# Turning the weighted sums in fewer, wider matmuls, and another order of work within a step

### What is the reference?

```python
# attention, layers 1 to 3 (slope 0.2, 0.2, 0.01)
e = leaky_relu(s[:, None] + t[None, :])
attention = softmax(where(adj > 0, e, -big), axis=1)
x = layernorm(x + elu(attention @ values))          # layer 1 adds x inside elu, too
# layer 4
agg = einsum('ji,jd->id', adj, x)
x = layernorm(x + relu(agg @ U.T / adj.sum(axis=0)[:, None]))
```

### Which lines change?

- `turn` takes all 128 rows of the stored sums as one stationary tile and turns both groups at once: two tiles in each of its two calls, in place of four half tiles.
- In a step TensorE issues the mask two steps ahead before the turns and other fills, not behind them.
- In layer 1 the even scores go to ScalarE and the odd ones to VectorE, and the bytes the other way round; ScalarE makes its bytes ahead of its copies of fills. VectorE's finishing pieces are put in even steps.
- In the last strip of layer 3 the first two scores go to ScalarE.
- `h_sum` goes; its place is part of `e_o`.

```diff
@@ -69,8 +69,8 @@
     def by_relu(k):
         L, s, u = k // KT, k % KT // TS, k % TS
         if L == LAYERS - 1 and s == NS - 1:
-            return False
-        return u % 2 == 1 if L == 0 else u % 8 not in (2, 5, 7)
+            return u < 2
+        return u % 2 == 0 if L == 0 else u % 8 not in (2, 5, 7)
 
     relus_to, maxes_to = [], []
     for k in range(LAYERS * KT):
@@ -79,7 +79,7 @@
 
 
     def by_vector(n):
-        return n >= EARLY0 and n % 2 == 1
+        return n >= EARLY0 and n % 2 == 0
 
     bytes_a, bytes_v = [], []
     for n in range(KT):
@@ -219,7 +219,7 @@
         sel_col = sb("sel_col", [P, 4], F32)
         sum_at = sb("sum_at", [P, PARTS], F32)
         ones = sb("ones", [P, P], F32)
-        turn_w = sb("turn_w", [P, 2, FA], F32)
+        turn_w = sb("turn_w", [P, 2, 2, FA], F32)
         lin_w = sb("lin_w", [P, FA], F32)
         wa_rows = sb("wa_rows", [P, LAYERS, 2, F], F32)
         s_col = sb("s_col", [P, 2, NB], F32)
@@ -240,7 +240,6 @@
         scale = sb("scale", [P, LAYERS], F32)
         unscale = sb("unscale", [P, LAYERS], F32)
         t_top = sb("t_top", [P, 2 * LAYERS], F32)
-        h_sum = sb("h_sum", [P, F], F32)
         half = sb("half", [P, SB], F32)
 
         x_aug = h_mem[:, :].rearrange("p (b f) -> p b f", f=F)
@@ -281,6 +280,10 @@
         flat = banks[:, :, :].rearrange("p k n -> p (k n)")
         misc = banks[:, 7, :]
         misc_b = misc.bitcast(BF16)
+        turned = misc[:, 0:4 * FA].rearrange("p (b h f) -> p h b f", b=2, h=2)
+
+        def turned_to(i):
+            return acc_sb[:, :, :].rearrange("p (h b) f -> p h b f", h=2)[:, :, 2 * i:2 * i + 2, :]
 
         def z(k):
             i = k % 2 if k < KT else (k - KT) % 3
...
@@ -543,9 +545,7 @@
 
             def copy_turned(name, S, h):
                 act.wait_ge(fill_done, fill_no[(name, S, h)] + 1)
-                act.activation(acc_sb[:, SB // 2 * h:SB // 2 * h + SB // 2, :],
-                               misc[:, 0:SB // 2 * FA].rearrange("p (b f) -> p b f", b=SB // 2), ACT.Copy)\
-                   .then_inc(fill_copied, 1)
+                act.activation(turned_to(h), turned, ACT.Copy).then_inc(fill_copied, 1)
 
             def copy_acc(S, early=False):
                 act.wait_ge(pv_done, TS * S + SPLIT if early else TS * (S + 1))
@@ -639,6 +639,8 @@
                             copy_acc(S, True)
                         if k + LEAD < KT * LAYERS and by_relu(k + LEAD):
                             relu(k + LEAD)
+                        if L == 0 and k + EARLY0 < SB * CH and not by_vector(k + EARLY0):
+                            to_bytes(k + EARLY0)
                         if S > 0:
                             if u - 1 in TURN_AT and not two_part(S - 1):
                                 copy_turned("turn", S - 1, TURN_AT.index(u - 1))
@@ -666,9 +668,6 @@
                                 copy_r2(version(S + 1, True), r2_at.index(u - 1))
                         if two_part(S) and u - 1 == EARLY_TURN_AT[0]:
                             copy_turned("early turn", S, 0)
-                        if L == 0 and k + EARLY0 < SB * CH and not by_vector(k + EARLY0):
-                            to_bytes(k + EARLY0)
-
             S = NS * LAYERS
             copy_acc(S - 1)
             for h in range(2):
@@ -725,7 +724,9 @@
             dve.tensor_copy(wa_rows[:, :, :, :], misc[:, 0:6 * F].rearrange("p (l k f) -> p l k f", l=3, k=2))\
                .then_inc(wa_rows_done, 1)
             dve.wait_ge(fold_ps_done, 1)
-            dve.tensor_copy(turn_w[:, :, 0:F], misc[:, F:3 * F].rearrange("p (l f) -> p l f", l=2))
+            for h in range(2):
+                part = slice(F * h, F * h + F)
+                dve.tensor_copy(turn_w[part, :, h, 0:F], misc[part, F:3 * F].rearrange("p (l f) -> p l f", l=2))
             dve.tensor_copy(lin_w[:, 0:F], misc[:, 0:F]).then_inc(fold_done, 1)
 
             dve.wait_ge(wa_rows_done, 1)
@@ -824,7 +825,7 @@
                 return dve.tensor_scalar(at_col[:, L % 2, blocks], t, a, None, ALU.mult)
 
             def split_sums(L):
-                hs = h_sum[:, :]
+                hs = e_o[:, 1, :]
                 dve.wait_ge(fill_done, fill_no[("hsum", L)] + 1)
                 dve.tensor_reduce(hs, misc.rearrange("p (b f) -> p f b", b=SB), AX_X, ALU.add).then_inc(fill_copied, 1)
                 dve.wait_ge(fill_copied, fill_no[("hsum", L)] + 1)
@@ -907,7 +908,11 @@
                     if i == 11:
                         dve.tensor_reduce(t_col[:, (L + 1) % 2, blocks], o, AX_X, ALU.add).then_inc(st_done, 1)
 
-            FINISH_AT = (6, 7, 9, 12, 14, 15, 20, 23, 25, 26, 28, 30)
+            def finish_at(L):
+                if L == 0:
+                    return (6, 8, 10, 12, 14, 16, 18, 22, 24, 26, 28, 30)
+                return (6, 7, 9, 12, 14, 15, 20, 23, 25, 26, 28, 30)
+
 
             def rescale_sums(S):
                 dve.wait_ge(fill_copied, fill_no[("early turn", S, 1)] + 1)
@@ -915,10 +920,8 @@
                 then(dve.tensor_tensor(acc_sb[:, :, :], acc_sb[:, :, :], wide(e_small[:, 7, :], FA), ALU.mult))
 
             def add_turned(S, h):
-                part = acc_sb[:, SB // 2 * h:SB // 2 * h + SB // 2, :]
                 dve.wait_ge(fill_done, fill_no[("turn", S, h)] + 1)
-                dve.tensor_tensor(part, misc[:, 0:SB // 2 * FA].rearrange("p (b f) -> p b f", b=SB // 2), part, ALU.add)\
-                   .then_inc(fill_copied, 1)
+                dve.tensor_tensor(turned_to(h), turned, turned_to(h), ALU.add).then_inc(fill_copied, 1)
 
             def split(s, i):
                 blocks = slice(SB * s, SB * s + SB)
@@ -966,8 +969,8 @@
                                 rescale_sums(S - 1)
                             if u - 1 in TURN_AT:
                                 add_turned(S - 1, TURN_AT.index(u - 1))
-                        if S > 0 and u in FINISH_AT:
-                            finish_rows(S - 1, FINISH_AT.index(u))
+                        if S > 0 and u in finish_at(L):
+                            finish_rows(S - 1, finish_at(L).index(u))
                         if two_part(S):
                             if u == COLUMNS_AT:
                                 dve.wait_ge(st_done, S)
@@ -1150,14 +1153,14 @@
                 next_fill((name, S, h))
                 pe.wait_ge(acc_copied, version(S, name == "early turn") + 1)
                 L = S // NS
-                part = slice(F * h, F * h + F)
-                for b in range(SB // 2):
-                    into = misc[:, FA * b:FA * b + FA]
+                for i in range(2):
+                    b, into = 2 * h + i, misc[:, 2 * FA * i:2 * FA * i + 2 * FA]
                     if L == 0:
-                        pe.matmul(into[:, 0:F], acc_t[part, P * b:P * b + P], ident[part, part], start=True, stop=True)
-                        last = pe.matmul(into[:, F:FA], den_t[:, P * b:P * b + P], den_at[:, h:h + 1], start=True, stop=True)
+                        two = into.rearrange("p (h f) -> p h f", h=2)
+                        pe.matmul(two[:, :, 0:F], acc_t[:, P * b:P * b + P], ident[:, :], start=True, stop=True)
+                        last = pe.matmul(two[:, :, F], den_t[:, P * b:P * b + P], den_at[:, :], start=True, stop=True)
                     else:
-                        last = pe.matmul(into, acc_t[part, P * b:P * b + P], turn_w[part, L - 1, :], start=True, stop=True)
+                        last = pe.matmul(into, acc_t[:, P * b:P * b + P], turn_w[:, L - 1, :, :], start=True, stop=True)
                 last.then_inc(fill_done, 1)
 
             def mask(k):
@@ -1224,6 +1227,10 @@
                             clear(range(4, 6))
                         fresh = u == 0 or two_part(S) and u == SPLIT
                         if not fresh:
+                            add(k)
+                        if k + LEAD < KT * LAYERS:
+                            mask(k + LEAD)
+                        if fresh:
                             add(k)
                         if S > 0 and u in TURN_AT:
                             turn("turn", S - 1, TURN_AT.index(u))
@@ -1257,11 +1264,6 @@
                                 r2_fill(version(S + 1, True), r2_at.index(u))
                         if two_part(S) and u in EARLY_TURN_AT:
                             turn("early turn", S, EARLY_TURN_AT.index(u))
-                        if k + LEAD < KT * LAYERS:
-                            mask(k + LEAD)
-                        if fresh:
-                            add(k)
-
             S = NS * LAYERS
             for h in range(2):
                 turn("turn", S - 1, h)
```

More of the change, by code:

```diff
@@ L370, in build @@
         LOADS_IN = 16 * (3 * LAYERS + 1)
-        CONSTS = 10
+        CONSTS = 11
         @block.sync
@@ L435, in _ @@
                 pool.memset(fold[:, F * side:F * side + F], 0.0).then_inc(fold_step, 1)
-            pool.memset(turn_w[:, :, F:FA], 0.0).then_inc(fold_step, 1)
+            pool.memset(turn_w[:, :, :, :], 0.0).then_inc(fold_step, 1)
```

(5 more changed lines are left out.)

### Where does the old version spend its time?

One profiled execution on the slowest core, in us unless ns is written; L12 is line 12 of the kernel. 1 busy time (PEld: TensorE's weight loads), 2 busy tenths in 40 slices (PEclk: granted clock), 3 DMA queues, 4 the chain that ended last, 5 costly groups with the idle time before them and its releaser, 6 DMA issues.

```text
span 3698.1 us, 62965 instructions
## 1 busy us (share of the span) xinstructions
PE 3456.0 (93%) x24650; PEld 1477.5 (40%) x24650; DVE 3243.3 (88%) x5052; ACT 3186.3 (86%) x3223; POOL 188.7 (5%) x158
## 2 busy tenths in 40 slices
PE   3299999999999999999999999999999999999997
PEld 3133333333333333344434443333344434444776
DVE  4898988989898698999999997998999899978887
ACT  5698988889898887899999999998999999986765
POOL 0000000000000000000000000100000000000332
PEclk9599999999999999999999999999999999999998
DMA  9887878778787511111122111111211122123663
GB/s 313 308 300 245 285 240 278 259 249 287 248 282 247 182 58 58 58 69 69 69 78 72 69 69 69 69 59 59 78 69 69 69 80 69 69 74 111 249 228 102
DMA packets 124137, 547.29 MB, mean 148 GB/s; under 512 B 21440, under 2 KB 25536, under 8 KB 91072
## 3 DMA queue, kind: packets, MB, share of 16 engines
q1 hardware_dynamic: 121776, 541.18, 42.3%
q10 hardware_dynamic: 2064, 2.10, 0.3%
HBM read 474.02 MB, written 69.21 MB: 147 GB/s over the span
## 4 chain that ended last, share of the span: by engine, by line
PE 61%; DVE 15%; issue 11%; ACT 9%; DMA 3%; SPq 1%; POOL 0%; DVEq 0%; ACTq 0%; POOLq 0%
PE banks L1194 27%; PE banks L1181 15%; DVE scrap L780 7%; PE banks L1295 6%; PE banks L1171 5%; ACT prob L609 4%; PE banks L1202 4%; DMA ring<-in_adj 3%; DVE banks L856 3%; ACT banks L598 2%; ACT ring L512 1%; DVE ring L939 1%; ACT rows L517 1%; PE banks L1160 1%; PE banks L1157 1%
## 5 line engine op out<-in xcount | busy, mean ns | idle before, releaser
L780 DVE CUSTOM_DVE_ANT_0 scrap<-ring,t_row 128x1024 int8<-128x1024 int8 x1536 | 1816.9, 1220 | 43.7 <-ACT ring L512 31.0
L1194 PE MATMUL banks<-prob,h_mem 128*64 128x512 f32 x6144 | 1679.0, 626 | 17.9 <-ACT prob L609 13.3
L856 DVE SCALAR_TENSOR_TENSOR banks<-rows,nb_col 128x1024 f32<-128x1024 f32 x680 | 876.4, 1291 | 290.3 <-ACT prob L609 210.1
L609 ACT ACTIVATE prob<-banks,at_col 128x1024 f32<-128x1024 f32 x856 | 952.4, 1113 | 192.2 <-PE banks L1181 178.7
L1181 PE MATMUL banks<-big_diag,ring 128*128 128x128 bf16 x12288 | 963.7, 222 | 61.1 <-DVE banks L856 60.1
L1181 PEld LDWEIGHTS banks<-big_diag,ring 128*128 128x128 fp8e4 x12288 | 699.1, 98 | 752.0 <-issue 450.8
L598 ACT ACTIVATE banks<-rows,tb_col 128x1024 f32<-128x1024 f32 x856 | 955.6, 1116 | 8.4
L609 ACT ACTIVATE prob<-banks,t_col 128x1024 f32<-128x1024 f32 x680 | 751.3, 1105 | 52.5 <-PE banks L1181 52.1
L1194 PEld LDWEIGHTS banks<-prob,h_mem 128*64 128x64 f32 x6144 | 308.7, 136 | 205.8 <-ACT prob L609 45.2
L512 ACT ACTIVATE ring<-ring 128x1024 int8<-128x1024 int32 x292 | 306.0, 1048 | 72.8 <-DMA ring<-in_adj 72.5
L1171 PE MATMUL banks<-rows_sb,sel 3*128 3x512 bf16 x1712 | 348.5, 388 | 0.0
(11 more groups left out here) (169 smaller groups left out, 1072.4 us busy)
## 6 DMA issues: line engine op xcount, KB each, us to landing
ring<-in_adj SPq DMA_DIRECT2D x512, 512.0 KB, 4.5
ring<-mask_bytes SPq DMA_DIRECT2D x192, 1024.0 KB, 4.8
mask_bytes<-ring SPq DMA_DIRECT2D x64, 1024.0 KB, 6.5
out_x<-x_cur SPq DMA_DIRECT2D x8, 256.0 KB, 3.8
prob<-in_L_gnn_a SPq DMA_DIRECT2D x6, 0.2 KB, 7.8
prob<-in_L_gnn_W SPq DMA_DIRECT2D x3, 16.0 KB, 7.7
x_cur<-in_x ACTq DMA_DIRECT2D x1, 0.2 KB, 13.4
prob<-in_L_gnn_U SPq DMA_DIRECT2D x1, 16.0 KB, 7.1
```

Source lines behind the costliest of these rows:

```text
L609: act.activation(prob[:, k % PROBS, :], z(k), ACT.Exp, bias=shift[:, lp, jb:jb + 1]).then_inc(exp_done, 1)
L780: dve.tensor_tensor_reduce(scrap[:, no % 2, :], chunk(g)[:, b, :], t_row[:, W * c:W * c + W], 1.0, -3.0e38, ALU.add, ALU.max, part_max[:, ...
L856: dve.scalar_tensor_tensor(out=z(k), in0=rows[:, S % 2, 0, :], scalar=nb_col[:, lp, jb:jb + 1], in1=rows[:, v % 2, 1, :], op0=ALU.max, op1 ...
L1194: last = pe.matmul(banks[F * h:F * h + F, 6, :], x_aug[:, jb, :], prob[:, k % PROBS, BANK * h:BANK * h + BANK], start=fresh, stop=False, s ...
```

### How long did it take before?

| what | value |
|---|---|
| median of three runs | 3692.09 us |
| profiled execution | 3699.99 us, span 3698.1 us |
| busy, TensorE / VectorE / ScalarE | 3456.0 (93%) / 3243.3 (88%) / 3186.3 us (86%) |
| two steps of layer 1, 600.27 to 604.71 us in the timeline | 4.44 us; idle of VectorE and ScalarE in them 0.26 and 0.20 us |
| granted TensorE clock, 555 to 740 us (layer 1) | 0.96 |
| granted TensorE clock, 1850 to 2220 us (layer 2) | 1.00 |
| chain that ended last, by engine | PE 61%, DVE 15%, issue 11%, ACT 9% |

### What happened to the run time?

New time over old: 0.9882, so faster.

The changed kernel takes 3645.02 us (median of four runs, 3643.44 to 3646.01) against 3687.34 us for the kernel before (four runs, the three ahead of the change and one beside it, 3682.36 to 3696.89). The ratio is 0.9882 with a 95% interval of 0.9858 to 0.9906: 1.2% faster, 42 us.

What follows compares the result with a forecast made beforehand. TensorE was taken to set the pace in layer 1, with the surplus around its turns. Savings of 22, 7, 20 and perhaps 5 us sum to 54 us; predicted 3640 us, range 3590 to 3685.

Steps and rivals of the forecast that it cites:

- TensorE sets the pace of layer 1, and the surplus sits around the turns: Layer 1: two steps take 4.44 us without gaps, 5.0 on average; about 18 us a strip extra, a few steps in.
- A turn of layer 1 gets 1.4 us shorter, 22 us in all: Layer 1 turns, 3.4 us each: half the instructions, twice as wide, take about 60% of the time; 16 turns, 22 us.
- Turns of layers 2 and 3 give 7 us: Turns there cost 1.1 us; 0.4 us saved in each; 7 us counted, as ScalarE and VectorE are nearly as full.
- the 14 us of all 36: Layers 2 and 3: 0.4 us saved in each of 36 turns, 14 us, of which 7 were counted.
- TensorE falls to half speed in a turn, and wide turns give half of the 40 us back: Layer 1: granted clock 0.96 loses some 40 us; denser, shorter turns should give back half, 20 us.
- The 20 us of the forecast: Layer 1: clock gain expected from denser, shorter turns, half of some 40 us of lost speed.
- Masks ahead of fills, and bytes ahead of copies, free 5 us: Order within a step, TensorE's masks and ScalarE's bytes: putting them ahead frees perhaps 5 us more.
- its way to end slower: ScalarE waits for fills behind a 0.55 us mask, delaying exponentials, clock still falling: about 3715 us; chance of slower 0.08.
- half of 130 us: Ten fills in 24 strips behind masks are 130 us; the slower case has half of that holding up the exponentials.
- The exchange of even and odd leaves each sum as it was: Even/odd exchange: moves load between steps but leaves each two-step sum unchanged; no gain counted.
- the 49 counted for them: Wide turns: 22 us from layer 1 turns, 7 from layers 2 and 3, 20 from the clock.

### Why the prediction came out as it did

The forecast was 3640 us, 52 us under the three runs it started from; measured was 3645.02 us, 42 us under the kernel before. The main cause of the gain is the turn itself: with the wide turns alone, and everything else as before, the kernel took 3633.21 us against 3691.94, ratio 0.9843; with everything but the wide turns it took 3697.20 us, no gain. The forecast named this cause; it mis-sized its terms and had one of them with the wrong sign.

- **TensorE sets the pace of layer 1, and the surplus sits around the turns.** It held. Two steady steps take 4.44 us before and after, and a strip of layer 1 went from 159.7 to 153.1 us in the full change, to 152.5 with the wide turns alone (profiled executions).
- **A turn of layer 1 gets 1.4 us shorter, 22 us in all.** Under-sized: its busy time went from 3.4 to 1.45 us, 1.95 us in 16 turns, or 31 us (in the timeline, from 2.9 to 0.9 us). Half the instructions, each twice as wide, took 43% of the time and not 60%, as each costs about as much as a narrow one: 308 ns on average for 128 columns of the features against 298 ns for 64, and 210 against 275 for the counts. Issuing the wide turns three times over in layer 1, which makes them 2.8 us long again, cost 25 us (3658.34 against 3633.21; by the ratios, 0.9924 against 0.9843, 30 us).
- **Weight loads.** Loading a wide tile, 128 rows x 128 columns, took 192 ns in the changed kernel, and loading a narrow one, 64 rows x 128 columns, 185 ns in the kernel before, so a tile of both row groups loads for the price of one. The Trainium skill, "TensorE: Matmul & The Clock Gate", section "LDWEIGHTS (loading the stationary operand)", says that the time of a load goes with its columns and not with its rows; the trace agrees.
- **Turns of layers 2 and 3 give 7 us.** Under-sized as well: between the first strip finished in layer 2 and the last of layer 3 the kernel with the wide turns alone took 1908.6 us and the kernel before 1921.9, 13 us. The saving of a turn was forecast well, 0.4 us, and measured (35.3 - 21.3) / 32 = 0.44 us; what missed is the half taken off the 14 us of all 36.
- **TensorE falls to half speed in a turn, and wide turns give half of the 40 us back.** It held in the main. Before, the granted clock over the 23 us around a strip's two turns was 0.70 in five strips of seven; with the wide turns it was 1.00, also when they were issued three times over and so took as long as the narrow ones. So it was their shape, not their being shorter, that kept the clock up. The narrow shape alone does not settle it: in the kernel before, 13 of 14 narrow turns of layer 1 were followed by a fall, with everything changed but the turns 6 of 14, and why is open. The kernel with the tripled turns is 0.9924 of the one before, 28 us; 13 of these are layers 2 and 3, and the 15 left are put down to the clock. In the profiled executions it is more, 3.8 us in each strip, or 30 us for eight; that of the kernel before, at 3699.99 us, was a long one. The 20 us of the forecast lie between.
- **Masks ahead of fills, and bytes ahead of copies, free 5 us.** This is the step that failed: the order costs 19 us. The full change without it took 3626.28 us, with it 3645.02; put into the kernel before alone it made that one slower too, 3707.53 against 3691.94 us. A mask of 0.55 us now stands ahead of every fill, so the rows of the next strip reach VectorE 0.55 us later (its wait for them grew from 43.2 to 50.3 us over 13 strips), and at the hand-over from layer 1 to layer 2 ScalarE waits 15 us for fills instead of 2, in a stretch that is 6 us longer; the hand-over from layer 2 to layer 3 is 6 us longer as well. The forecast had this very mechanism as its way to end slower, at half of 130 us, and left it out of the likeliest case; the loss came to a seventh of 130. (With half of the 130 lost and nothing back from the clock, its own terms add up to some 3723 us, not 3715.) Most of the loss falls where only the mask's place can act. Between the profiled executions of the full change and of the one without the order it is 6.0 us at the finishing step in the last strip of layer 1 (1281.72 and 1275.75 us), from which strip on there are no bytes left to make, and 21.9 us at the last one of layer 3 (3352.18 and 3330.33 us). Put into the kernel before alone, the order made the stretch from that step in layer 1 to the finishing step in the last strip but one of layer 3 longer by 18.5 us (1892.36 against 1873.83 us). The bytes' place was not tried by itself.
- **The exchange of even and odd leaves each sum as it was.** It held as far as the runs can tell: alone it gave 0.9990 of the time before (0.9977 to 1.0004), and beside the wide turns 0.9835 with it and 0.9843 without, with intervals that overlap.

The terms as measured: 30 us from the turns' length, 28 from their shape and from layers 2 and 3, about 6 from the exchange if that is anything, less 19 for the order. That is 45 us, against 42 measured between the medians. That the total came near the forecast is in part luck: the wide turns gave 9 us more than the 49 counted for them and the exchange perhaps 6, while the order took 19 us where 5 were to come back.

### What carries over to other kernels?

A term in a sum that says "this also frees a little" needs its own row: ask who waits for the work that is moved back, as well as who waited for what is moved ahead. Put small results that other engines must still copy ahead of bulk work that has slack: here the masks ran two steps ahead, and the fills were waited for, the first score of each strip by 0.55 us more. And where small matmuls come in pairs on separate row groups, one tile of both groups is worth trying: here it halved the instructions at nearly the same time for each (308 against 298 ns), and the clock stayed up behind it.

### What did the runs show of the hardware?

- TensorE fell to half speed while it was busy without a gap. The lines are from the timeline of the kernel before (start us, us):

```profile
639.28 0.43 PE L1157 MATMUL banks<-ident,e_x 64*128 64x64 f32 x2
639.64 0.56 PE L1158 MATMUL banks<-den_at,e_o 128*128 128x1 f32 x2
640.13 0.61 PE L1171 MATMUL banks<-rows_sb,sel 3*128 3x512 bf16 x2
640.67 1.03 PE L1181 MATMUL banks<-big_diag,ring 128*128 128x128 bf16 x8
641.63 1.98 PE L1194 MATMUL banks<-prob,h_mem 128*64 128x512 f32 x4
```

  The turn began at 637.25 us at full speed, its last piece was slow already (0.56 us at 639.64, against 0.38 for its fellows), and the four passes of the sums then took 1.98 us instead of 1.08. The granted clock was 1.00 from 637 to 639 us and 0.50 from 641 to 646; it came back near 646.5 us and fell again at the end of the second turn. What ran before each of these two falls were matmuls of 64 rows x 64 columns and of 128 rows with one column. Tiles of 128 rows with 128 and 2 columns, for as long a time, were followed by no fall in any of 14 turns. The Trainium skill states two levels, 2.4 and 1.2 GHz, in "TensorE: Matmul & The Clock Gate", Part 1; the trace agrees, with granted clocks of 1.00 and 0.50.
- Narrow turns were not always followed by a fall: 13 of 14 in layer 1 of the kernel before, 6 of 14 with everything changed but the turns.
- The kernel before ran from 3679.22 to 3701.65 us over 21 runs, the one with wide turns alone from 3631.99 to 3634.73 over four. That the falls make this spread is not shown: with tripled wide turns, at a clock of 1.00 in layer 1, four runs lay 6.9 us apart (3653.92 to 3660.78), and with narrow turns and the exchange alone ten runs lay 5.8 us apart (3683.15 to 3688.90).
- A wait of 1.74 us for ScalarE was also followed by half speed, for about 3 us, in a strip's first steps in the kernels that have both the exchange and the wide turns; their clock over 23 us at a strip's beginning was 0.93 in most strips. In one strip of the full change a wait of 1.75 us was followed by none (621.32 us, clock 1.00 from 620 to 643 us).
